# One output sum instead of two for the routed expert results of a transformer block

## The diff under test

There is one sum, the output. Both tiles of a pair add to it, and each scatter-add waits for the one before it, which is always of the other tile index. The early shared results (pairs 0 to 9) are no longer stored by ScalarE's queue; GpSimd issues accumulating DMAs to the output for them, once the residual rows are stored, at fixed places between its remaining tasks. The joins are gone. Late pairs but the last are added to the output by accumulating DMAs; the rows of the last pair are loaded to SBUF, and VectorE adds them to y before a plain store. Clearing the second sum falls away.

```diff
@@ -159,7 +159,7 @@
 
     identf, iota16, iotap, ebase, cnt, zero = (keep[k] for k in ("identf", "iota16", "iotap", "ebase", "cnt", "zero"))
     QK, XM, SUM, XN2, XS = (scratch[k] for k in ("QK", "XM", "SUM", "XN2", "XS"))
-    X2 = SUM[0][0:T].rearrange("(u t p) d -> u t p d", t=2, p=P)
+    X2 = SUM[0:T].rearrange("(u t p) d -> u t p d", t=2, p=P)
 
     s_w = sem("s_weights")
     s_ws = sem("s_shared_expert_weights")
@@ -447,10 +447,7 @@
 
             wait(s_zero, 1)
             wait(s_w, 16 * 5)
-            late = SUM[1][EARLY * P:T].rearrange("(t p) d -> p t d", p=P)
-            pool.dma_start(late, zero[:, 0:D].unsqueeze(1).to_broadcast([P, T // P - EARLY, D])).then_inc(s_clear, 16)
-            for to in range(2):
-                pool.dma_start(SUM[to][T:T + P], zero[:, 0:D]).then_inc(s_clear, 16)
+            pool.dma_start(SUM[T:T + P], zero[:, 0:D]).then_inc(s_clear, 16)
 
         def rstd(u, mv_, rs_, ready, steps, done):
 
@@ -1400,7 +1394,7 @@
             self.exists = not known or 0 <= h < H2
             self.kind = SHARED if known and not H0 <= h < H1 else ROUTED
             self.late = known and h >= H1
-            self.summed = known and h >= H1 + 2
+            self.summed = known and h == H2 - 1
             self.j = [(h - H0) * 2 + i for i in range(2)] if self.kind == ROUTED else None
             self.t = None if self.kind == ROUTED else [(h if h < H0 else h - (H1 - H0)) * 2 + i for i in range(2)]
             self.routed = h - H0
@@ -1508,6 +1502,12 @@
             if is_at(following, H0):
 
                 all_of("xm_stored")
+            if is_at(pair, H1 + 2):
+
+                wait(s_yp, H1)
+                for i in range(2):
+                    wait(s_add[i], 16 * (NR // 2))
+                sp.dma_start(sums, SUM[T - 2 * P:T].rearrange("(t p) d -> p t d", p=P)).then_inc(s_sl, 16)
             if following.exists and following.kind == ROUTED:
 
                 after(wait, s_yp, following.h - 1)
@@ -1559,12 +1559,29 @@
                                         None).then_inc(s_pad, 16)
 
         chain = heads["gpsimd"](pool, between)
-        chain(24, 72)
+        def add_early(h):
+
+            pair = Pair(h, h // 2, h % 2)
+            for i in range(2):
+                wait(s_y, 2 * h + i + 1)
+                pool.dma_start(rows_of(SUM, pair.t[i]), yt[:, pair.slot(i)], accum_op=ALU.add).then_inc(s_yst[pair.slot(i)], 16)
+
+        chain(24, 45)
+        all_of("x2_stored", "cleared")
+        for h in range(3):
+            add_early(h)
+        chain(45, 57)
+        for h in range(3, 5):
+            add_early(h)
+        chain(57, 72)
+        for h in range(5, 7):
+            add_early(h)
         pads()
+        for h in range(7, H0 - 1):
+            add_early(h)
         for n in range(E // 2):
             weights_ready(n)
-
-        all_of("x2_stored", "cleared")
+        add_early(H0 - 1)
         for r in range(4):
             wait(s_yst[r], 16 * (H0 // 2))
 
@@ -1574,9 +1591,9 @@
             for i in range(2):
                 wait(s_y, 2 * pair.h + i + 1)
 
-                after(wait, s_add[i], 16 * pair.routed)
+                after(wait, s_add[1 - i], 16 * (pair.routed + i))
                 at = idx[:, pair.slot(i):pair.slot(i) + 1]
-                pool.indirect_dma_start(SUM[i], bass.IndirectOffsetOnAxis(ap=at, axis=0), yt[:, pair.slot(i)], None,
+                pool.indirect_dma_start(SUM, bass.IndirectOffsetOnAxis(ap=at, axis=0), yt[:, pair.slot(i)], None,
                                         compute_op=ALU.add).then_inc(s_add[i], 16)
 
         def body(before, pair, following, later):
@@ -1589,41 +1606,13 @@
         for i in range(2):
             wait(s_add[i], 16 * (NR // 2))
 
-        def join(t, n):
-
-            rows = slice(t * P, (t + 2) * P)
-            pool.dma_start(SUM[0][rows], SUM[1][rows], accum_op=ALU.add,
-                           max_dma_last_dim=8192).then_inc(s_join[n], 16)
-
-        def load_sum(o, n, to, s):
-            t = EARLY + 2 * n
-            pool.dma_start(sums[:, to], SUM[o][t * P:(t + 2) * P].rearrange("(t p) d -> p t d", p=P)).then_inc(s, 16)
-
         def add_late(pair):
-            if not pair.summed:
-
-                wait(s_join[pair.h - H1], 16)
             for i in range(2):
                 wait(s_y, 2 * pair.h + i + 1)
-                pool.dma_start(rows_of(SUM[0], pair.t[i]), yt[:, pair.slot(i)], accum_op=ALU.add).then_inc(s_lst[pair.slot(i)], 16)
-
-        wait(s_yp, H1)
-        load_sum(1, 2, 2, s_sl[2])
-        for n in range(2):
-            join(EARLY + 2 * n, n)
-        load_sum(1, 3, 3, s_sl[3])
-        for m in range(LATE // 2 - 1):
-            for t in (4 * m, 4 * m + 2):
-                join(t, 2)
-            if m == 1:
-                for n in range(4, LATE // 2):
-                    load_sum(1, n, n, s_sl[n])
-            if m == 2:
-                load_sum(0, LATE // 2 - 1, 0, s_sl0)
-            add_late(Pair(H1 + m, (H1 + m) // 2, (H1 + m) % 2))
-        for n in range(2):
-            wait(s_join[n], 16)
-        wait(s_join[2], 16 * (EARLY // 2))
+                pool.dma_start(rows_of(SUM, pair.t[i]), yt[:, pair.slot(i)], accum_op=ALU.add).then_inc(s_lst[pair.slot(i)], 16)
+
+        for h in range(H1, H2 - 1):
+            add_late(Pair(h, h // 2, h % 2))
         for r in range(4):
             wait(s_lst[r], 16 * ((LATE // 2 - 1 + (r < 2) * ((LATE // 2 - 1) % 2)) // 2))
 
@@ -1648,15 +1637,11 @@
 
                 if isinstance(pair.h, int) and pair.routed < 2:
                     after(act.wait_ge, s_yst[pair.slot(i)], 16 * pair.q)
+                elif pair.late and pair.h >= H1 + 2:
+                    act.wait_ge(s_lst[pair.slot(i)], 16 * ((pair.h - H1) // 2))
                 else:
                     act.wait_ge(s_add[i], 16 * (pair.routed - 1))
                 act.activation(yt[:, pair.slot(i)], ps_y[:, i], ACT.Copy).then_inc(s_y, 1)
-
-        def store(pair):
-            for i in range(2):
-                act.wait_ge(s_y, 2 * pair.h + i + 1)
-                act.sem_inc(s_acg, 1)
-                act.dma_start(rows_of(SUM[1], pair.t[i]), yt[:, pair.slot(i)]).then_inc(s_yst[pair.slot(i)], 16)
 
         def two_more(n):
 
@@ -1679,8 +1664,6 @@
             last_units(chain, pair, "b")
             if before.exists and not before.summed:
                 y_out(before)
-            if before.exists and before.kind == SHARED and not before.late:
-                store(before)
             last_units(chain, pair, "c")
             if isinstance(pair.h, int) and pair.h in WEIGHTS_AT:
                 two_more(WEIGHTS_AT[pair.h])
@@ -1793,23 +1776,13 @@
             dve.tensor_copy(idx[:, 2 * pair.par:2 * pair.par + 2],
                             token[:, 2 * pair.par:2 * pair.par + 2]).then_inc(s_idx, 1)
 
-        def sums_of_last():
-            n = LATE // 2 - 1
-            dve.wait_ge(s_sl0, 16)
-            dve.wait_ge(s_sl[n], 16)
-            dve.tensor_tensor(sums[:, n], sums[:, n], sums[:, 0], ALU.add).then_inc(s_both, 1)
-
         def y_sum(pair):
-            n = pair.h - H1
             dve.wait_ge(s_yp, pair.h + 1)
-            if pair.h == H2 - 1:
-                dve.wait_ge(s_both, 1)
-            else:
-                dve.wait_ge(s_sl[n], 16)
+            dve.wait_ge(s_sl, 16)
             for i in range(2):
 
-                dve.wait_ge(s_lst[pair.slot(i)], 16 * (n // 2))
-                dve.tensor_tensor(yt[:, pair.slot(i)], ps_y[:, i], sums[:, n, i], ALU.add).then_inc(s_y, 1)
+                dve.wait_ge(s_lst[pair.slot(i)], 16 * ((pair.h - H1) // 2))
+                dve.tensor_tensor(yt[:, pair.slot(i)], ps_y[:, i], sums[:, i], ALU.add).then_inc(s_y, 1)
 
         def body(before, pair, following, later):
             if before.exists:
@@ -1949,7 +1918,7 @@
     scratch = {
         "QK": dram("qk_parts", [NU, NH // 2, NQ + 1, PARTS * DH, SEQ], BF16),
         "XM": dram("x_plus_memory", [NU, 2, P, D]),
-        "SUM": [out, dram("second_sum_rows", [T + P, D])],
+        "SUM": out,
         "XN2": dram("xn2_rows", [NU, 2, P, D]),
         "XS": dram("rows_by_expert", [zero_row + P, RW]),
     } | {k: v for k, v in a.items() if k.startswith("c_")}
```

More of the change, by code:

```diff
@@ L1282, in attention @@
     done = {"xn2_stored": [(s_xn2st[r], 16 * (NU // 2)) for r in range(2)], "x2_stored": [(s_x2st, 16 * NU)],
-            "x_added": [(s_xa, NU)], "xm_stored": [(s_xmst, 16 * NU)], "logits": [(s_lg, NU)], "cleared": [(s_clear, 16 * 3)],
+            "x_added": [(s_xa, NU)], "xm_stored": [(s_xmst, 16 * NU)], "logits": [(s_lg, NU)], "cleared": [(s_clear, 16)],
             "scattered": [(s_sct[r], 2 * K * 16 * (NU // 2)) for r in range(2)], "parts": [(s_parts, 2 * NU)],
@@ L1343, in feed_forward @@
     wts_flat = wts_sb[:, :, :].rearrange("p e n -> p (e n)")
-    sums = wts_flat.rearrange("p (n t d) -> p n t d", t=2, d=D)
+    sums = wts_flat[:, 0:2 * D].rearrange("p (t d) -> p t d", d=D)
     room = wts_flat[:, (E - 2) * W:(E - 2) * W + NR * (E + 9)]
```

(5 more changed lines are left out.)

## The program it belongs to

```python
def ffn(x):                                     # x: 4096 tokens x 512, after a layer norm
    scores = sigmoid(x @ router_w.T)
    _, topk_idx = top_k(scores + e_bias, 4)     # 4 of 16 experts a token
    topk_w = take_along_axis(scores, topk_idx, axis=1)
    topk_w = topk_w / (topk_w.sum(-1, keepdims=True) + 1e-20)
    combine = zeros((T, E)).at[arange(T)[:, None], topk_idx].add(topk_w)
    for e in range(16):
        g, u = split(x @ gate_up[e].T, 2, axis=1)        # 192 + 192 columns
        routed += combine[:, e:e + 1] * (silu(g) * u @ down[e].T)
    shared = silu(x @ shared_gate.T) * (x @ shared_up.T) @ shared_down.T
    return routed + shared
x = x + attention(layernorm(x))
x = x + ffn(layernorm(x))
```

## Baseline

| | before |
|---|---|
| median of 3 runs | 1981.87 us |
| profiled execution | 1984.66 us |
| span of the profile | 1982.4 us |
| PE busy | 1883.8 us (95%) |
| DVE busy | 1032.3 us (52%) |
| ACT busy | 983.6 us (50%) |
| POOL busy | 928.0 us (47%) |
| routed pairs, first to last scatter-add issued | 1247.3 to 1912.9 us |
| bytes moved by DMA | 275.59 MB |

### One profiled run, no edit

How to read it: one execution, slowest core, us unless ns; L and a number is a source line. 1 busy time by engine, 2 the same in 40 slices (tenths; PEclk the granted TensorE clock), 3 DMA queues, 4 the chain that set the end, 5 groups by cost and what they waited for, 6 DMA issues and landing times.

```text
span 1982.4 us, 34933 instructions
## 1 busy us (share of the span) xinstructions
PE 1883.8 (95%) x9240; PEld 972.2 (49%) x9241; DVE 1032.3 (52%) x1989; ACT 983.6 (50%) x1919; POOL 928.0 (47%) x1131
## 2 busy tenths in 40 slices
PE   6799999999999999999999898999999999999995
PEld 5344445444544454445333354555555555555552
DVE  5667787887788877877887142221221122122111
ACT  2356776677677766776676432233233323323320
POOL 3532566676666656665543551333333333333342
PEclk9899999999999999999999999999999999999998
DMA  6423233533353335333452697677777777777779
GB/s 201 101 62 83 68 95 125 152 106 95 127 149 106 99 122 149 105 93 108 137 159 94 231 319 266 141 141 142 143 142 140 143 143 139 146 142 141 144 162 199
DMA packets 158486, 275.59 MB, mean 139 GB/s; under 512 B 28640, under 2 KB 64736, under 8 KB 155552
## 3 DMA queue, kind: packets, MB, share of 16 engines
q1 hardware_dynamic: 109712, 148.10, 26.7%
q0 software_dynamic: 41392, 106.96, 26.7%
q10 hardware_dynamic: 7264, 19.09, 2.8%
HBM read 143.55 MB, written 136.27 MB: 141 GB/s over the span
## 4 chain that ended last, share of the span: by engine, by line
PE 76%; DVE 10%; ACT 4%; DMA 4%; issue 3%; POOL 1%; SPq 1%; ACTq 1%; DVEq 0%; POOLq 0%
PE ps_gu L1882 21%; PE ps_pv L1191 10%; PE ps_exp L1178 8%; PE ps_max L1164 7%; PE ps_y L1901 7%; DVE mx L954 7%; PE ps_y L1905 4%; PE ps_x L1861 4%; PE ps_misc L1084 3%; ACT prob L707 2%; PE ps_misc L1098 1%; PE ps_misc L1133 1%; DMA out<-yt 1%; PE ps_misc L1072 1%; PE ps_misc L1055 1%
## 5 line engine op out<-in xcount | busy, mean ns | idle before, releaser
L954 DVE TENSOR_REDUCE mx<-ps_max 128x2 f32<-128x1024 f32 x512 | 618.2, 1220 | 177.9 <-PE ps_max L1164 163.6
L707 ACT ACTIVATE prob<-ps_exp 128x512 f32<-128x512 f32 x1024 | 584.6, 597 | 162.7 <-PE ps_exp L1178 143.2
L1178 PE MATMUL ps_exp<-qs,ks 98*128 98x512 bf16 x1024 | 392.7, 384 | 20.9 <-ACT prob L707 16.8
L1882 PE MATMUL ps_gu<-wts_sb,xT 128*128 x1152 | 402.7, 493 | 0.3 <-issue 0.2
L1579 POOL DMA_INDIRECT out<-yt,idx x72 | 112.4, 1561 | 470.5 <-ACT yt L1653 463.9
L1164 PE MATMUL ps_max<-ks,qs 96*128 96x512 bf16 x1024 | 310.0, 384 | 7.5 <-DVE mx L954 7.3
L1756 DVE COPY hT<-ps_h 128x384 f32<-128x384 f32 x88 | 49.1, 558 | 472.4 <-PE ps_h L1891 472.4
L1882 PEld LDWEIGHTS ps_gu<-wts_sb,xT 128*128 128x128 f32 x1152 | 207.3, 190 | 169.7 <-issue 55.2
L1191 PE MATMUL ps_pv<-prob,vs 128*32 128x512 f32 x2048 | 250.4, 607 | 0.0
L1643 ACT ACTIVATE gs<-ps_gu 128x192 f32<-128x192 f32 x176 | 58.3, 331 | 377.7 <-PE ps_gu L1882 374.3
L1178 PEld LDWEIGHTS ps_exp<-qs,ks 98*128 98x128 bf16 x1024 | 99.9, 98 | 200.9 <-ACT prob L707 86.9
(11 more groups left out here) (191 smaller groups left out, 2156.9 us busy)
## 6 DMA issues: line engine op xcount, KB each, us to landing
xt<-rows_by_expert SPq DMA_DIRECT2D x144, 264.5 KB, 2.8
dnr_sb<-in_dnr SPq DMA_DIRECT2D x144, 128.0 KB, 2.6
qk_parts<-parts POOLq DMA_DIRECT2D x112, 120.0 KB, 3.5
qs<-qk_parts SPq DMA_DIRECT2D x64, 192.0 KB, 3.0
wts_sb<-in_wts ACTq DMA_DIRECT2D x12, 1024.0 KB, 8.1
x_sb<-in_x SPq DMA_DIRECT2D x16, 512.0 KB, 4.6
qs<-qk_parts SPq DMA_DIRECT2D x64, 128.0 KB, 3.0
x_plus_memory<-am SPq DMA_DIRECT2D x16, 512.0 KB, 5.2
```

The source lines that it names most:

```text
L707: act.activation(prob[:, s, q], ps_exp[:, q % 2], ACT.Exp, scale=SCALE).then_inc(s_exp, 1)
L954: dve.tensor_reduce(mx[:, k % 2, 4 * s + 2 * p:4 * s + 2 * p + 2], ps_max[:, p], AX_X, ALU.max).then_inc(s_maxd, 1)
L1178: pe.matmul(ps_exp[:, q % 2], ks[0:ROWS + MROWS, kk, s * P:(s + 1) * P], qs[0:ROWS + MROWS, kk, q], start=True, stop=True).then_inc(s_sc, 1)
L1882: mm = pe.matmul(ps_gu[:, i, 0:2 * I], xT[:, i, d], w, start=(d == 0), stop=(d == DC - 1))
```

## Expected

TensorE bound the routed stretch before, at 9.33 us a pair; the change would hold it to the scatter-adds' pace. 1982 + 112 - 14 + 3 = 2083 us, taken as 2072, 8 times in 10 between 2015 and 2110.

## Timing with the edit

Slower: a run takes 7.0% more time than it did.

The kernel takes 2121.94 us in the median of 8 runs (2119.09 to 2127.95), against 1984.33 us for the kernel before in the same runs (1980.1 to 1986.58): 1.0702 times as long, with a 95% interval of 1.0685 to 1.0718. The change makes it 138 us slower.

A forecast was written before the change was run, and what follows sets the result against it.

The forecast's parts named there:

- the chain: Routed stretch: every scatter-add waits for the one before to land, a pair takes 10.9 us instead of 9.33, 112 us added.
- the length of a link: Routed scatter-adds: about 4.7 us from issue to landing plus 0.75 us to the next issue, 5.45 us.
- A hope counted as a term: Routed scatter-adds: an add no longer overlapping its twin may land a little sooner, so 2072 us was taken instead of 2083.
- The early shared results: Before the routed stretch: GpSimd adds them between its own tasks, after the residual rows are stored, holding ScalarE up 3 us.
- The end: After the last routed y: joins and their landings go, about 59 us needed instead of 73, some 14 us back.
- strongest way to be wrong: Routed stretch: lone add lands in 4.3 us or less, next issue 0.3 later, giving 1970 us; chance of faster 0.06.

## Review

### Why the prediction had the cause right and the size wrong

The prediction said that putting all routed scatter-adds in one chain would make a pair last 10.9 us instead of 9.33 (the two issues it read are 9.35 apart), and gave 2072 us, between 2015 and 2110. It measured 2121.94 us against 1984.33 before, 138 us slower instead of 90, and outside the range.

The main cause is the chain, as forecast. With the chain's wait alone put into the kernel before, two sums and joins kept, the time went from 1983.89 to 2143.28 us, 159 us more. With the chain alone taken out of the changed kernel it went from 2121.94 to 1979.80 us, 142 us less. In the changed kernel ScalarE copied y without delay for the first 40 us of the routed stretch; once the four y tiles were full (from about 1300 us on) it waited for a landing with each copy, and TensorE fell to 167.5 busy us of 200 at an unchanged granted clock of 1.00.

**The step that failed: the length of a link.** It was put at 4.7 us of landing and 0.75 us of gap, 5.45 us. Read add by add in the changed kernel's trace, a landing takes 4.79 us in the mean for the first tile of a pair and 5.07 for the second, and the gap to the next issue 0.84 us: 5.63 and 5.91 us, 11.5 us a pair. From the first to the last add that is 824.6 / 143 = 5.77 us a link. The 0.32 us per link are 144 x 0.32 = 46 us, the largest part of what the prediction lacked. The landing was rounded down from a median of 4.8 of the add that had gone first; the second add of a pair had landed in 5.1 us in the median, and the chain holds both kinds. The gap was taken near the low end of two readings, 0.72 and 0.88 us.

**A hope counted as a term.** 11 us were taken off because an add that no longer overlaps its twin might land sooner. It hardly does: over all 144 adds the mean landing was 4.93 us in the changed kernel and 4.95 in the same kernel with two sums and two adds in flight. Nothing in the trace before had shown a lone add.

**The early shared results were put at 3 us and cost 19.** With them stored again by ScalarE's queue the changed kernel took 2102.52 us. The prediction looked at ScalarE waiting for its buffers; what happened is that GpSimd stood up to 12.8 us in an early add's wait while the slot and scatter tasks of the last rows stood behind it, so that TensorE waited 14.1 us for its first routed rows instead of 4.6, and 7.7 us more in two waits that the kernel without the early adds does not have.

**The clearing was put at nothing and gave 8.** The prediction has no term for the second sum's clearing, which moved 3 MB in the first 80 us. All four traces of kernels without it reach a GpSimd task of this early part at 74.6 to 75.6 us, and the two with it at 82.7 and 83.4 us.

**The end was put at 14 us gained and gave 32.** The time from the last scatter-add to the end was 69.5 us before and 37.6 after. In the changed kernel without the chain it was 52.8 us, so 17 us come from the shorter end, near the forecast; the other 15 are TensorE's lead, as it had worked through two late pairs while the chain was still landing. In the kernel before, whose end waits for the joins, the chain shortens that time by only 5 us (69.5 to 64.6). That difference of 10 us is most of why the chain costs 142 us in the changed kernel and 159 in the old one.

The five corrections, +46, +11, +16, -8 and -18 us on 2072, come to 2119, near the 2122 measured.

The prediction named as its strongest way to be wrong that a pair's two links might fit under TensorE's time for a pair. With the same chain of plain scatters, which leaves the summing out, that is what happens: the landing was 2.9 us in the median and the kernel took 1978.97 us. The add is what makes the link long: 1.55 us instead of 0.96 on GpSimd for the issue, and 4.9 instead of 2.9 us to the landing.

The Trainium skill, DMA: Bandwidth & Descriptors, section Anatomy of one DMA, fits a transfer issued by GpSimd as about 2.0 us and its bytes at 436 GB/s. By it an estimate for 128 rows of 2 KB (262,144 bytes) is 2.6 us. The plain scatter is near that with 2.9 us; the accumulating one, with 4.9, is not, and a chain of estimates of 2.6 us would have fitted under TensorE's pair. The measurement decides: an add has to be priced from an add.

The waits of the chain have to stay, by the same page: its section Rules for kernel authors says that an accumulating transfer reads its destination and writes it later, so that a write landing in between is lost, and that one has to wait for the earlier transfer's semaphore. No run here leaves that wait out. Two tiles of a pair can hold rows of the same token, as they may belong to different experts.

### What to carry to other kernels

A second accumulator buys parallelism between read-modify-write transfers, not only bandwidth. Before merging two, multiply landing plus gap to the next issue by the adds in one period and compare it with the period of the engine that bounds the kernel; here that was 11.5 against 9.35 us, and 72 periods turned a surplus of 2.2 us into 159. Take the landing as the mean over all adds, with no discount for less overlap, and before giving an in-order engine a new wait, look at what stands behind it in its queue.

### What the runs showed of the hardware

- An indirect accumulating DMA of 128 rows of 2 KB landed in 4.9 us in the median, the same without the add in 2.9 us; GpSimd was busy with the issue for 1.55 and 0.96 us.
- Whether two adds were in flight together, to two tensors, or came one by one hardly moved the landing: 4.8 and 5.1 us in the median for the two tiles of a pair side by side, 4.8 and 5.0 in one chain.
- From a landing that GpSimd slept for to its next issue it took 0.8 us in the median in all three kernels with one chain of adds, and 0.81 us with plain scatters; with nothing to wait for, the time from the end of one issue to the next was 0.30 us.
- Adding costs DMA time that the profile's megabytes do not show. Between 1500 and 1700 us the software queue moved about as many megabytes with 42 adds as with 44 plain scatters, at very different shares of the 16 engines, and both pages give 135.16 MB read from HBM over the whole span. Two sums with adds, and then the plain scatter (packets, MB, share):

```profile
q0 software_dynamic: 6126, 11.14, 41.4%
```

```profile
q0 software_dynamic: 3440, 11.27, 17.3%
```

- Small transfers landed late beside a bulk one. In the stretch in which GpSimd's queue cleared 3 MB, eight transfers of 120 KB issued by SyncE landed in 10.1 us in the median, and in 2.9 us without the clearing.
